# A DLRM tower with one-hot lookups: one comparison per half feature in place of one per block

## What was changed

The inner loop of `make_onehot` over the 4 or 5 blocks of a half, one tensor_scalar each with the row number as a scalar of its partition, becomes one tensor_tensor over all 4 or 5 blocks. Its first operand repeats the 256 ids of the feature once for each block, its second repeats each row number 256 times; both repeats are strides of zero over tiles in SBUF. Slots, semaphores and values are as they were.

```diff
                     slot = block_slot(p, f, half)
-                    for i in range(KT[f] // 2):
-                        t = half * (KT[f] // 2) + i
-                        ins = dve.tensor_scalar(onehot[slot][:, i, :], idh[0:KR, f, :, 0],
-                                                rown[:, tcol[KT[f]] + t:tcol[KT[f]] + t + 1], None, ALU.is_equal)
-                    ins.then_inc(s_oh, 1)
+                    h = KT[f] // 2
+                    at = tcol[KT[f]] + half * h
+                    these = idh[0:KR, f, :, 0].rearrange("p (o b) -> p o b", o=1).to_broadcast([KR, h, PAIR])
+                    numbers = rown[:, at:at + h].rearrange("p (t o) -> p t o", o=1).to_broadcast([KR, h, PAIR])
+                    dve.tensor_tensor(onehot[slot][:, 0:h, :], these, numbers, ALU.is_equal).then_inc(s_oh, 1)
```

## What the kernel has to compute

```python
# ids (2048, 27), 27 tables of 1000 to 125000 rows x 128, fp32
e = jnp.stack([tbl_0[ids[:, 0]], ..., tbl_26[ids[:, 26]]], axis=1)   # (2048, 27, 128)
interactions = jnp.einsum('bnd,bmd->bnm', e, e)
i, j = jnp.triu_indices(27, k=1)
z = interactions[:, i, j]                                            # (2048, 351)
h = jnp.concatenate([z, dense_ctx], axis=1)                          # (2048, 367)
h = jnp.maximum(h @ W_top1 + b_top1, 0.0)                            # 512
h = jnp.maximum(h @ W_top2 + b_top2, 0.0)                            # 256
y = h @ W_top3                                                       # (2048, 1)
```

## Where the time went without the edit

| what | before |
|---|---|
| median of 3 runs | 434.71 us (434.52 to 437.66) |
| the profiled execution's own time, and its span | 435.19 us, 433.1 us |
| TensorE matmuls busy | 352.5 us, 81% |
| GpSimd busy, nearly all of it indirect DMAs (L236, 278 of them) | 269.2 us, 62% |
| VectorE busy | 257.9 us, 60% |
| of it the one-hot comparisons (L280, 674 of them) | 207.3 us |
| ScalarE busy | 170.7 us, 39% |
| TensorE busy from 200 to 300 us, at a granted clock of 1.00 | 96.22 us |
| wait of TensorE for one-hot blocks, whole run | 10.6 us in 2 waits |

### Profiler output for the unedited kernel

The page is one execution under the profiler, slowest core; times in us unless marked ns, Lnnn a source line. Parts: engine busy times, 40 slices in busy tenths (PEclk is TensorE's granted clock), DMA queues, the critical chain, the costliest instruction groups (busy, mean ns, idle before and its releaser), DMA issues.

```text
span 433.1 us, 14910 instructions
## 1 busy us (share of the span) xinstructions
PE 352.5 (81%) x6194; PEld 329.1 (76%) x6194; DVE 257.9 (60%) x749; ACT 170.7 (39%) x321; POOL 269.2 (62%) x286
## 2 busy tenths in 40 slices
PE   0674535896882899899999999999989998999467
PEld 1664525885872899889987998799979997999366
DVE  4797247545360767757685859495939494835102
ACT  2364116342230354425452645164416451545112
POOL 6778722777777777777777777777777777200000
PEclk9997855699595999999999999999999999999889
DMA  7979932225335226452536223823332235100000
GB/s 150 209 189 253 145 91 70 57 53 74 98 59 108 59 51 72 100 108 57 71 97 112 51 70 100 107 59 69 96 113 58 64 100 94 42 2 1 5 2 2
DMA packets 26713, 35.94 MB, mean 83 GB/s; under 512 B 10257, under 2 KB 20625, under 8 KB 26690
## 3 DMA queue, kind: packets, MB, share of 16 engines
q0 software_dynamic: 8896, 18.24, 15.7%
q10 hardware_dynamic: 11488, 9.31, 15.7%
q1 hardware_dynamic: 6306, 8.06, 8.0%
HBM read 35.58 MB, written 0.01 MB: 82 GB/s over the span
## 4 chain that ended last, share of the span: by engine, by line
PE 63%; issue 13%; POOL 8%; DMA 7%; DVE 6%; ACT 2%; SPq 1%; POOLq 0%; DVEq 0%; ACTq 0%
PE xb L490 28%; PE gb L510 12%; POOL rows L236 8%; PE mb L526 7%; PE tb L498 6%; DVE onehot L280 5%; PE mb L534 5%; DMA rows<-tbl,idx 4%; DMA idx<-ids 3%; PE mb L542 1%; PE mb L518 1%; PE xb L598 1%; ACT emb L340 1%; SPq L191 1%; SPq L185 0%
## 5 line engine op out<-in xcount | busy, mean ns | idle before, releaser
L236 POOL DMA_INDIRECT rows<-tbl,idx x278 | 268.4, 965 | 101.0 <-issue 94.5
L280 DVE TENSOR_SCALAR onehot<-idb,rown 125x256 fp32r<-125x256 uint16 x674 | 207.3, 381 | 70.5 <-PE xb L490 59.0
L490 PE MATMUL xb<-onehot,tab 125*128 125x256 f32 x1348 | 192.2, 299 | 10.6 <-DVE onehot L280 10.6
L490 PEld LDWEIGHTS xb<-onehot,tab 125*128 125x128 f32 x1348 | 177.6, 202 | 11.7 <-issue 10.7
L348 ACT ACTIVATE emb<-tb 128x384 f32<-128x384 f32 (+1 forms) x80 | 88.7, 1109 | 66.9 <-PE tb L498 66.4
L340 ACT ACTIVATE emb<-xb 128x128 f32<-128x128 f32 x154 | 53.0, 462 | 110.5 <-PE xb L490 73.5
L510 PE MATMUL gb<-emb 128*32 128x27 f32 x4096 | 55.5, 199 | 41.1 <-issue 27.0
L510 PEld LDWEIGHTS gb<-emb 128*32 128x32 f32 x4096 | 46.8, 113 | 50.8 <-issue 44.5
L498 PE MATMUL tb<-ident,rows 128*128 128x128 f32 x278 | 48.7, 296 | 23.5 <-DMA rows<-tbl,idx 19.3
L289 DVE STREAM_TRANSPOSE zrow<-gb 128x864 f32<-128x864 f32 x16 | 17.3, 1083 | 83.6 <-PE gb L510 83.6
L498 PEld LDWEIGHTS tb<-ident,rows 128*128 128x128 f32 x278 | 34.6, 151 | 28.7 <-DMA rows<-tbl,idx 13.7
(11 more groups left out here) (40 smaller groups left out, 69.2 us busy)
## 6 DMA issues: line engine op xcount, KB each, us to landing
idb<-ids_t ACTq DMA_DIRECT2D x14, 640.0 KB
rows<-tbl,idx POOLq DMA_INDIRECT x278
raw<-tbl SPq DMA_DIRECT2D x6, 448.0 KB
raw<-tbl SPq DMA_DIRECT2D x4, 560.0 KB
idb<-ids_t SPq DMA_DIRECT2D x2, 256.0 KB, 6.0
w1s<-w SPq DMA_DIRECT2D x1, 512.0 KB, 5.9
w2s<-w SPq DMA_DIRECT2D x1, 512.0 KB, 6.9
idb<-ids_t SPq DMA_DIRECT2D x1, 384.0 KB
```

What stands on the lines that cost most here:

```text
L236: pool.indirect_dma_start(out=rows[s][:, FG * g + j, :], out_offset=None, in_=tables[f][:, :], in_offset=bass.IndirectOffsetOnAxis(ap=idx[ ...
L280: ins = dve.tensor_scalar(onehot[slot][:, i, :], idh[0:KR, f, :, 0], rown[:, tcol[KT[f]] + t:tcol[KT[f]] + t + 1], None, ALU.is_equal)
L490: ins = pe.matmul(bank[:, 0:PAIR], tab[f][:, part, t, :], onehot[slot][:, i, :], start=(t == 0 and part == 0), stop=(t == KT[f] - 1 and pa ...
```

## On the chip

Change in run time: +6.6%.

The changed kernel takes 465.76 us (median of 4 runs, 462.02 to 468.88) against 436.19 us before in the same comparison: a ratio of 1.066, 95% interval 1.0533 to 1.0788, so 29.6 us slower. The profiled execution took 468.37 us, its span is 466.4 us.

A forecast was written before the change was run, and what follows sets the result against it. GpSimd's held-up gathers were to set each step instead of TensorE (44.0 us): seven steps add 49 us and the first step some 5 us, giving about 488 us, range 450 to 520.

The forecast's parts named there:

- VectorE gains little and off the path: On VectorE: four comparisons take 1.24 us, one tensor_tensor of 1024 columns 1.23 us; some microseconds gained in all, off the path.
- a gather which meets a two-input instruction waits for its end: On GpSimd: a gather of 0.94 us starting inside a two-input tensor_tensor took 1.56 or 1.92 us, ending about 0.8 us after it.
- Some 0.3 us each: Mean loss per GpSimd gather: one that meets a tensor_tensor loses 0.6 to 0.7 us, and about half meet one.
- the half I assumed: On GpSimd in each step: about half of the 34 gathers meet one of the 20 tensor_tensors.
- Seven such steps: Steps set by GpSimd, 34 x 1.55 = 53 us, 9 us over today's, say 7 us with bursts: 49 us in all.
- Some 5 us: The first step's 40 gathers, on the chain too, add this much to the kernel.

## Looking back

### Why the prediction was right in its direction and too large in its size

The kernel took 465.8 us against 436.2 us, where 488 us were predicted. The main cause is that the merged comparison is one long VectorE instruction with two inputs in SBUF, and GpSimd can't get through the start of a gather (one indirect DMA) while one runs. Gathers went from 965 to 1161 ns in the mean, 54.4 us in all, and GpSimd, which before finished its last gather 62.0 us ahead of the end, took over the chain of work that ended last: gathers are 61% of it, 8% before. Two controls show that it is this: with the two-input comparison replaced by a comparison of as many blocks in one instruction whose only input in SBUF is the ids, beside one number for each partition, the kernel took 438.3 us, and gathers inside its 1.54 us instructions stayed at 0.94 us; with two-input comparisons of one block each, held gathers took 1.04 us and the kernel 438.8 us, against 436.6 us for the kernel before in the same comparison. In both the gathers still lost some 14.5 us in all, and GpSimd's lead covered most of that.

Point by point:

- That VectorE gains little and off the path held. Its busy time fell from 257.9 to 246.9 us and nothing was won by it; with the long one-input instructions VectorE had even less to do (208.1 us), and the kernel was no faster.
- That a gather which meets a two-input instruction waits for its end held. It was read from the rows of the table split near the start before, where two gathers took 1.56 and 1.92 us.
- "Some 0.3 us each", the mean loss of a gather, was too much. In the steps after the first, 94 of 238 gathers took 1.0 us or more, fewer than the half I assumed, and they lost 0.5 us in the mean: 0.2 us for each gather. Where VectorE stood idle, waiting for TensorE to use its blocks, gathers kept 0.94 us.
- "Seven such steps", each 7 us longer because GpSimd would set it, was the step that failed most. It gave GpSimd a slack of 1.5 us in each step of 44.0 us (its 34 gathers at 1.24 us are 42.2 us, not the 42.5 it says, which are at 1.25) and nothing beside. But GpSimd had a lead over TensorE, built up near the start: a step near the start takes TensorE 58 us (from 111.1 to 169.2 us) and GpSimd's part of one only 42.5 us. With the merged form for the first half of each feature alone the last gather came 21 us later and the kernel took the same time, 436.0 us. In the changed kernel the last gather came 59.6 us later, 62.0 - 35.7 = 26.3 us of that was lead, and the other 33.3 us are the growth of the span. (This sum comes out by how its terms are defined. What tests it are the free 21 us, and the run with the merged form in all steps but the first, for which it gave a span of 454 us and 456.5 us were measured.) On TensorE two steps after the long one were still 44.0 us, and the later ones 47.6 to 47.9 us: some 3.8 us more than 44.0 each, not 7.
- "Some 5 us" for the first step was too little. TensorE was 16.9 us late by the second step. At the start GpSimd is on the chain (46% of it up to 130 us, 26% before) and has no lead: the first 40 gathers gave 7.0 us, those of the second step 6.6 us, and a wait of TensorE in its first gram products, 10.4 us before and 16.1 us after, 5.7 us more, partly overlapping. With the merged form in the first step alone the kernel took 445.6 us against 436.6.
- The errors go both ways: 49 us predicted for seven steps, some 16 us of the span found there and at the end; 5 us for the start, 17 us found. Together 54 us were predicted, and 33.3 us are the growth of the profiled spans, 29.6 us that of the medians. The 16 us are 9.9 us in the later steps and 6.5 us behind the last of them, a part that the prediction left out: there TensorE's same 709 matmuls were busy 35.7 us against 30.8, at a mean granted clock of 0.83 against 0.92. The two errors offset each other in part: with the start alone put right the sum is some 501 us, with the rest alone some 456 us, both inside the stated 450 to 520 us.

What stays open: why TensorE's wait near the start is 10.4 us in the kernel before and 16.1 us after. It was 16.0 us with the first step alone merged and 15.1 us with the long one-input instructions, and 8.9 to 9.6 us in the other three runs. In all seven traces it falls behind the same 202 of the 256 matmuls of the first gram products, and ends 2.2 to 2.7 us after a packet of 16 KB moved in the DMA queue of kind "instruction" (at 58.4 us before, at 70.8 us after). So TensorE may have waited for its next instructions there; what makes the packet late isn't shown. The wait may come with a late first step or vary by itself; no run here isolates it. It can also be a part of what the run with the first step alone merged lost.

### What to carry to other kernels

Before fewer, longer VectorE instructions are made, look at what GpSimd does beside them: here a form with two SBUF inputs, or a long one-input form that ran at the double rate, held back an indirect DMA of GpSimd to its end, and the shorter each was, the less a gather lost. Then ask how late the held engine may be over the whole kernel, by the time between its last work and the end, and not only how full it is in one step: here a delay of 21 us below that lead cost nothing, what went beyond it lengthened the kernel, and at the start, where there was no lead yet, GpSimd's lateness was TensorE's.

### What the runs showed of the hardware that was not expected

- The same tensor_scalar with repeated ids took 0.77 us for 4 blocks (1024 columns) and 1.54 us for 5 blocks (1280 columns). The Trainium skill, VectorE: DVE Perf Modes, section "Mode 2×_2P", names an even outermost dimension as what lets a one-input SBUF instruction produce two results a cycle, or an odd one that is equal in source and destination. The case of 4 agrees. In the case of 5 the kernel writes 5 blocks on both sides, and the rate was the single one all the same. But the five blocks of the destination lie end to end and the source repeats one row five times, and no run shows how the two are encoded, so whether this case meets that condition stays open.
- A short tensor_scalar of 256 columns took 0.34 us (median), a tensor_tensor of 256 took 0.42 us, and one of 1024 took 1.22 us. By the last two, as an estimate, a tensor_tensor costs about 1.04 ns for a column and 0.15 us beside. From start to start the short ones were 0.31 and 0.34 us apart, so 4 of the old ones were 1.24 us and the merge saved VectorE only 11 us.
- Gathers in a run of short two-input instructions lock to them: 1.34 to 1.35 us from start to start, four instructions of 0.34 us.
